# A graph network kernel whose first layer multiplies x by its weights ahead of the neighbour sum

## The chip, the cores and the metric

One core of a Trainium2 chip runs the kernel. The metric is the device time of one execution in microseconds (us). TensorE multiplies into PSUM, VectorE and ScalarE do the elementwise work, GpSimd and SyncE mostly issue DMAs. Each engine has a queue of its own, worked in order, and semaphores tie them together.

## The reference

There are N = 3125 nodes with 64 features and E = 53125 edges sorted by dst, each node with at least its own loop.

```python
# layer 0
h = x @ W.T
s, cnt = segment_sum(h[src], dst), segment_sum(1, dst)
x = layernorm(x + s / max(cnt, 1))
# layer 1: two rounds of message passing with a GRU cell
h = x
for t in range(2):
    a = concat([h[dst], h[src], e]) @ W_msg[t] + b_msg[t]
    act = segment_sum(a, dst) / deg
    h = gru_cell(act, h, W_ih[t], W_hh[t], b_ih[t], b_hh[t])
out = layernorm(x + h)
```

## The kernel before

Sums over neighbours are matrix products with the dense adjacency matrix A (source by destination), which the kernel builds in SBUF as float16 (`big`, read as `a3`). The nodes are 25 blocks of 125.

**Head.** SyncE and ScalarE load dst, src, the weights and x. VectorE finds where windows of edges start (`count`, `pointers`), GpSimd gathers the first windows of src and dst (`kwin0_in`), VectorE turns them into codes, TensorE transposes these. Two sets of GRU weights are multiplied together (`weights(0)`, `weights(1)`). The keys of all edges are stored to DRAM by ScalarE, and GpSimd gathers the later windows from them. `keep_clock` issues matmuls whose result nobody reads.

**Loop.** Twelve whole steps (`ITS`) and a half one build A and the sums of edge features. Step `it` covers 250 destinations, blocks 2*it and 2*it + 1. Its order is written out by hand, once per engine, in `build_step`. VectorE compares codes with a ramp (`one_hots`, six batches a step in a ring of three buffers, L686) and does the same for edges (`one_es`, L695); TensorE multiplies the one-hot matrices (`adjacency`, L1203), ScalarE copies each unit of four products from PSUM to `a3` (L1000). `edge_features` (L1214) sums edge features with ten windows of float32. In the same step the first layer's sum of step `it` - 1 is made: `gcn_sweep` (L1221) multiplies x, split into a high and a low float16 part (`xparts`), with the step's columns of A, in two pieces of 13 and 12 matmuls. ScalarE copies the sum (`gcn_sums`), `gcn_dense` (L1228) multiplies it by W, and `degrees` (L1236) counts edges. ScalarE takes both out (`gcn_out`). VectorE's queue also holds checks of the inputs (`checks`), most in steps 3 and 4, and GpSimd's holds the bias arithmetic (`bias`, steps 2 to 9).

VectorE may fill batch 2 of a step only when TensorE has consumed batch 5 of the step before; the next batches follow in the same way, three behind.

**Hand-over.** After the loop the first layer's result has features in rows. `gcn_back` (L1303) transposes it to nodes in rows, ScalarE scales it by 1/degree, GpSimd adds x, VectorE takes mean and variance (`gcn_stats`) and normalises (L751). Tile by tile (4 blocks) the result is split again for the next sums, transposed (L1358), and `two_sweeps` (L1294) multiplies it with two tiles' columns of A.

**Rounds.** Two rounds of seven tiles: a sweep of A, the mean (L737), dense products (L1343, L1347) and the GRU, then the final normalisation and the stores.

Of the kernel before, what the change touches and what calls it, by code (L numbers as in the profile page):

```python
# [26 lines left out]
P = 125  # L27
# [11 lines left out]
NT = 7  # L39
# [15 lines left out]
KW = 126  # L55

# [23 lines left out]
def build(nc, x, src, dst, e, w0, w_msg, b_msg, w_ih, w_hh, b_ih, b_hh, out):  # L80
# [3 lines left out]
    with ctx:  # L84
# [14 lines left out]
        work = sb("work", [128, 7630])  # L99
# [4 lines left out]
        onesb = sb("onesb", [128, 128], bf16)  # L104
        loscale = sb("loscale", [128, 1])
        eps_col = sb("eps_col", [128, 1])
        w0t = sb("w0t", [128, H])
# [41 lines left out]
        iota_k = take(128, bf16)  # L149
        iota_d = take(SD)  # L150
# [8 lines left out]
        xparts = take(NB * 2 * H, f16).rearrange("p (b f) -> p b f", b=NB)  # L159
        ering = take(SS * SC * H).rearrange("p (s c f) -> p s c f", s=SS, c=SC)  # L160
        gsum = more(STEP)
        estart_i = more(NS, i32)

# [41 lines left out]
        stats, bad, bad1, xsum = take(5), take(5), take(1), take(1)  # L205
        w0_in = take(2 * H)
# [8 lines left out]
        part_of = take(3)  # L215
        bpart = [take(4 * H, bf16) for _ in range(3)]
        bsel = take(4 * H)
# [19 lines left out]
        def back_bank(t):  # L237

            return bank((2, 3, 5, 2)[t // 2])[:, (t % 2) * 4 * H:(t % 2 + 1) * 4 * H]

        one_eb = one_e_flat.bitcast(bf16).rearrange("p (c n t) -> p c n t", c=SC, t=2)
# [17 lines left out]
        bias_ready, bias_c, bias_done = sem("bias_ready"), sem("bias_c"), sem("bias_done")  # L259
# [9 lines left out]
        esum_ready, esum_free = sem("esum_ready"), sem("esum_free")  # L269
# [4 lines left out]
        parts_ready = sem("parts_ready")  # L274
# [27 lines left out]
        def _(sp):  # L302
# [26 lines left out]
            def general():  # L329
# [3 lines left out]
                sp.wait_ge(gcn_used, ITS)  # L333
# [36 lines left out]
        def _(pool):  # L370
            pool.memset(dst_i[:, EC:EC + 1], N).then_inc(consts, 1)
            pool.memset(ones[:, :], 1.0).then_inc(consts, 1)
            pool.memset(onesb[:, :], 1.0).then_inc(consts, 1)
# [22 lines left out]
            pool.wait_ge(consts, 11)  # L396
# [3 lines left out]
            pool.wait_ge(consts, 14)  # L400
# [3 lines left out]
            pool.memset(bias3[:, :], 0.0).then_inc(rows_set, 1)  # L404
            pool.memset(rows_of[:, :], 0.0).then_inc(rows_set, 1)
# [47 lines left out]
            for j in range(1, 5):  # L453
                pool.wait_ge(ptrs_ready, 3 if j < 3 else 4)
# [4 lines left out]
            bc = Chain(pool, bias_c)  # L459
            tt = nc.gpsimd.tensor_tensor  # L460
            bf = bias_f[0:BR, :]

            def bias(it):

                if it == 2:
                    pool.wait_ge(ewin_in, 16)
                    pool.wait_ge(kwin0_in, 2 * 16)
                    pool.wait_ge(kwin_in, 4 * 16)
                    pool.wait_ge(bias_ready, 2)
                    pool.wait_ge(w_done, 3)  # L470
                    bc.done(tt(part_of[0:BR, :], ident[0:BR, 0:3], ident[0:BR, 32:BR], ALU.add))
                if it in (2, 3):
                    r = it - 2
                    rows = slice(32 * r, 32 * r + 3)
                    own = w_he[r][0:H, 0:2 * H]
                    bc.done(tt(own, own, wh_in[r][0:H, 0:2 * H], ALU.add))
                    bc.done(tt(bias_f[rows, 0:3 * H], bias_f[rows, 0:3 * H], bi_in[rows, :], ALU.add))
                    bc.done(tt(bias_f[rows, 0:2 * H], bias_f[rows, 0:2 * H], bh_in[rows, 0:2 * H], ALU.add))
                    bc.done(pool.tensor_copy(bias_f[rows, 3 * H:4 * H], bh_in[rows, 2 * H:3 * H]))
                if it in (4, 5, 6):  # L480
                    k = it - 4
                    bc.done(pool.tensor_copy(bpart[k][0:BR, :], bf))
                    if k < 2:
                        bc.done(tt(bf, bf, bpart[k][0:BR, :], ALU.subtract))
                if it in (7, 8, 9):
                    k = it - 7
                    to = bf if k else bsel[0:BR, :]
                    bc.done(tt(to, bpart[k][0:BR, :], part_of[0:BR, k:k + 1].to_broadcast([BR, 4 * H]), ALU.mult))
                    if k:
                        bc.done(tt(bsel[0:BR, :], bsel[0:BR, :], bf, ALU.add))  # L490
                if it == 9:
                    pool.tensor_copy(bias3[0:BR, :], bsel[0:BR, :]).then_inc(bias_done, 1)

            for it in range(1, ITS):
                load_windows(it, SS_SP, SS, True)
                bias(it)
# [987 lines left out]
```

## Time and profile before

| | us |
|---|---|
| median of 3 runs | 359.83 (359.53 to 360.46) |
| profiled execution | 360.86 |
| its span, first to last instruction | 359.1 |
| TensorE matmuls busy | 308.9 |
| VectorE busy | 223.1 |
| ScalarE busy | 151.3 |
| GpSimd busy | 57.8 |

The profile times every instruction of one execution. Busy times are averages over stages with different limits. TensorE's matmuls are pipelined: the duration of one (about 220 ns) is its latency, and its cost is the distance from its start to the next one's. TensorE runs at one of two clock levels, 1.2 or 2.4 GHz; the granted clock is 0.50 or 1.00 of full speed, and a mean over both in a stretch that has both. The clock's mean over the span is 0.907.

### The profile page before, as it was taken

How to read it: one execution, taken by the hardware profiler on the slowest of the kernel's cores; microseconds unless marked ns; L12 is line 12 of the kernel's file. 1: busy time of each engine (PE TensorE's matmuls, PEld its weight loads, DVE VectorE, ACT ScalarE, POOL GpSimd, SP SyncE). 2: the span in 40 equal slices, each digit the busy share in tenths (PEclk: the TensorE clock that was granted, in tenths of full speed). 3: DMA queues.
4: the chain of work that ended last, by engine and by line, in shares of the span. 5: the costliest groups of instructions: out<-in, count | busy, mean ns of one | idle time of the engine just before them, and what ended most of it. 6: DMA issues, size and time to landing. Idle time of an engine off the chain costs nothing.

```text
span 359.1 us, 7718 instructions
## 1 busy us (share of the span) xinstructions
PE 308.9 (86%) x2802; PEld 239.5 (67%) x2802; DVE 223.1 (62%) x545; ACT 151.3 (42%) x347; POOL 57.8 (16%) x111
## 2 busy tenths in 40 slices
PE   0854889998999999999999749969999899999840
PEld 0423888787989989888998734546666646666630
DVE  3667847779487779877883189552444454444583
ACT  1233343756547656665666466522222221111421
POOL 6602310512302110331010121201111000000001
PEclk9998558898589999999999867998999999999995
DMA  4560221332322533343332000000000000000022
GB/s 109 130 171 15 76 90 51 97 117 72 106 59 91 148 107 101 91 148 99 109 100 64 2 1 1 2 0 0 2 0 3 0 0 2 0 0 2 0 50 47
DMA packets 24562, 20.32 MB, mean 57 GB/s; under 512 B 9488, under 2 KB 23601, under 8 KB 24524
## 3 DMA queue, kind: packets, MB, share of 16 engines
q1 hardware_dynamic: 18544, 14.77, 14.8%
q0 software_dynamic: 1856, 3.80, 3.5%
q10 hardware_dynamic: 4124, 1.24, 1.5%
q8 instruction: 24, 0.39, 0.5%
q14 instruction: 14, 0.11, 0.1%
HBM read 18.78 MB, written 1.01 MB: 55 GB/s over the span
## 4 chain that ended last, share of the span: by engine, by line
PE 69%; DVE 17%; issue 4%; DMA 3%; ACT 3%; POOL 1%; PEld 0%; DVEq 0%; SPq 0%; PEldq 0%; ACTq 0%
PE PS L1214 19%; PE PS L1203 12%; PE PS L1294 11%; PE PS L1221 9%; PE PS L1343 5%; PE PS L1347 4%; DMA big<-in_dst,big 2%; PE PS L1358 2%; PE PS L1332 2%; DVE work L751 2%; PE PS L1236 1%; DVE rdeg L686 1%; DVE work L737 1%; ACT work L1112 1%; DMA big<-in_dst 1%
## 5 line engine op out<-in xcount | busy, mean ns | idle before, releaser
L1000 ACT ACTIVATE big<-PS 128x500 f16<-128x500 f32 (+2 forms) x163 | 83.5, 573 | 69.1 <-PE PS L1203 68.6
L686 DVE TENSOR_TENSOR rdeg<-work 128x1008 bf16<-128x1008 bf16 (+1 forms) x127 | 81.3, 686 | 37.6 <-PE PS L1203 36.6
L1294 PE MATMUL PS<-big,work 125*128 125x500 f16 (+1 forms) x350 | 70.9, 356 | 0.0
L1214 PE MATMUL PS<-work 128*64 128x25 f32 x1000 | 69.3, 226 | 0.0
L1214 PEld LDWEIGHTS PS<-work 128*64 128x64 f32 x1000 | 66.7, 149 | 2.8 <-issue 0.6
L1294 PEld LDWEIGHTS PS<-big,work 125*128 125x128 f16 x350 | 32.3, 97 | 33.0 <-issue 1.9
L1221 PE MATMUL PS<-big,work 125*128 125x250 f16 (+1 forms) x325 | 43.0, 290 | 1.3 <-DVEq L617 1.3
L1203 PE MATMUL PS<-rdeg 128*128 128x125 bf16 x401 | 35.3, 233 | 6.1 <-DVE rdeg L686 5.1
L811 DVE TENSOR_TENSOR work<-work,PS 125x256 f32<-125x256 f32 (+1 forms) x14 | 5.5, 392 | 52.1 <-ACT work L1112 51.9
L1221 PEld LDWEIGHTS PS<-big,work 125*128 125x128 f16 x325 | 32.7, 107 | 6.1 <-DVEq L617 1.7
L1203 PEld LDWEIGHTS PS<-rdeg 128*128 128x128 bf16 x401 | 26.6, 105 | 14.8 <-DVE rdeg L686 8.4
L436 POOL DMA_DIRECT2D work<-in_edge_attr x24 | 13.3, 556 | 114.8 <-PE PS L1214 113.9
L1343 PE MATMUL PS<-w_he,HE 128*125 128x256 f32 x100 | 30.0, 382 | 0.0
L1112 ACT ACTIVATE work<-PS 125x512 f32<-125x512 f32 (+1 forms) x14 | 7.7, 551 | 51.7 <-PE PS L1347 50.2
L1347 PE MATMUL PS<-w_ag,work 128*125 128x192 f32 x100 | 24.4, 326 | 0.0
L686 DVE TENSOR_TENSOR work<-work 128x1008 bf16<-128x1008 bf16 (+1 forms) x25 | 21.6, 864 | 0.0
L1347 PEld LDWEIGHTS PS<-w_ag,work 128*125 128x125 f32 x100 | 18.8, 188 | 2.9
L1203 PE MATMUL PS<-work,rdeg 128*128 128x125 bf16 x224 | 18.4, 230 | 2.1 <-DVE work L686 2.1
L1343 PEld LDWEIGHTS PS<-w_he,HE 128*125 128x125 f32 x100 | 18.0, 190 | 1.5 <-issue 0.2
L695 DVE TENSOR_TENSOR work<-work 128x500 f32<-128x500 f32 x25 | 18.6, 780 | 0.0
L1203 PEld LDWEIGHTS PS<-work,rdeg 128*128 128x128 bf16 x224 | 15.0, 104 | 3.2 <-DVE work L686 2.3
L534 POOL TENSOR_TENSOR HE<-HE,rdeg 64x500 f32<-64x500 f32 (+1 forms) x7 | 7.9, 1128 | 54.9 <-ACT rdeg L1051 54.9
(192 smaller groups left out, 308.9 us busy)
## 6 DMA issues: line engine op xcount, KB each, us to landing
work<-in_edge_attr SPq DMA_DIRECT2D x101, 128.0 KB, 2.2
work<-in_edge_attr POOLq DMA_DIRECT2D x24, 128.0 KB, 2.9
X<-in_x ACTq DMA_DIRECT2D x1, 781.2 KB
out<-work SPq DMA_DIRECT2D x1, 500.0 KB
out<-work SPq DMA_DIRECT2D x1, 250.0 KB
big<-in_dst SPq DMA_DIRECT2D x1, 207.5 KB
big<-in_src SPq DMA_DIRECT2D x1, 207.5 KB
key_scratch<-big ACTq DMA_DIRECT2D x1, 207.5 KB
```

Source lines behind the costliest of these rows:

```text
L436: pool.dma_start(ering[:, s, :, :], e[bass.ds(at, SWIN), :].rearrange("(p c) f -> p c f", c=SC)).then_inc(e_in[s], 16)
L534: nc.gpsimd.tensor_tensor(HE[H:128, cols], HE[H:128, cols], rdeg[H:128, cols], ALU.mult).then_inc(emean_ready, 1)
L686: v.tensor_tensor(two[:, 0:m, 0:KW].rearrange("p g (k t) -> p g k t", t=2), codes[:, bass.ds(it * SG + first, m), :].unsqueeze(2).to_broad ...
L695: v.tensor_tensor(one_e[:, k:k + 5, :, :], ecode[:, bass.ds(it * SS + k, 5), :].unsqueeze(3).to_broadcast([128, 5, SC, SD]), iota_d.unsque ...
L1000: act.activation(a3_unit(it, u, n), bank(UBANK[u % 5], n * P).rearrange("p (g s d) -> p s g d", g=n, d=GD), ACT.Copy).then_inc(unit_free, 1)
L1112: a.activation(rz[0:P, 0:n, :], gates[:, 0:n, 0:2 * H], ACT.Sigmoid).then_inc(rz_ready, 1)
L1203: ins = mm(bank(UBANK[u % 5])[:, k * P:k * P + P], one_lo[i % 3][:, g - first, :], one_hi[i % 3][:, g - first, 0:P], start=True, stop=True)
L1214: ins = mm(PS[H:128, 5, s * SD:(s + 1) * SD], ering[:, s, c, :], one_e[:, s, c, :], start=(c == 0), stop=(c == SC - 1))
L1221: ins = mm(bank(7, w), xparts[0:P, s, :], a3(i, s, 0, w)[0:P], start=(s == 0), stop=(s == NB - 1))
L1294: ins = mm(bank(S % 2, w), parts[S // NT][0:P, s, :], a3_tile(t, s)[0:P], start=(s == 0), stop=(s == NB - 1))
L1343: mm(PS[0:P, at, lo:lo + 4 * H], own, w_he[r][:, :], start=False, stop=False)
L1347: ins = mm(PS[0:P, at, lo:lo + 3 * H], mean, w_ag[r][:, :], start=False, stop=i % 2 == 1 or i == n - 1)
```

## The change

- **Weights first.** In step 0 TensorE transposes x (`x_tiles`), ScalarE copies it to `HE`, TensorE multiplies it by W and by 2048 W (`y_tiles`), ScalarE takes the high float16 part and VectorE the low one (`y_rest`) into `yparts`, whose last column is 1. `keep_clock` goes.
- **Sums by nodes.** `gcn_block` takes A's blocks as the stationary operand and `yparts` (129 columns) as the moving one: 50 matmuls a step for 25. The result has nodes in rows, with the degree in its last column. `gcn_dense`, `degrees`, `gcn_sums`, `gcn_out` and `gcn_back` go.
- **Normalised in the loop.** Two steps later VectorE adds the sum to x and takes its moments (`gcn_take`, ahead of batch 1), ScalarE the root (`gcn_std`, ahead of unit 4), VectorE the factors (`gcn_scale`, ahead of batch 5), ScalarE normalises (`gcn_norm`).
- **Moved.** All six `count`s stand ahead of the codes; the keys follow in pieces; SyncE stores them and holds its first edge windows until the first gathers have landed. The checks are spread over steps 3 to 9. The bias sums are made by TensorE within `weights`, their split by VectorE in steps 7 and 8, and GpSimd's part goes. `weights(1)` stands behind the transposes of the first codes.

```diff
@@ sync
             sp.wait_ge(estart_ready, 1)
+            sp.wait_ge(kwin0_in, 2 * 16)
             load_windows(0, 0, SS_SP, False)
+            sp.wait_ge(key_ready, 1)
+            sp.dma_start(key_dram.rearrange("(p c) -> p c", c=EC), key[0:P, :]).then_inc(key_out, 16)
@@ vector
+            for n in range(2, 6):
+                count(n)
+            pointers(1, 5)
...
+            def y_rest(t):
...
+                dve.wait_ge(yhi_ready, t + 1)
+                v.scalar_tensor_tensor(yparts[0:P, sl, H:2 * H], yparts[0:P, sl, 0:H], -LO, y[:, :, H:2 * H],
+                                       ALU.mult, ALU.add).then_inc(y_split, 1)
+            def gcn_take(i):
+                n = 2 if i < ITS else 1
+                sl = slice(2 * i, 2 * i + n)
+                S = bank(7, n * YW, P).rearrange("p (b f) -> p b f", b=n)
+                dve.wait_ge(gsum_ready, i + 1)
+                ch.add(v.tensor_scalar(rnode[0:P, sl], S[:, :, 2 * H], 1.0, None, ALU.max))
+                ch.done(v.tensor_scalar(gsum[0:P, 0:n, :], S[:, :, H:2 * H], 1.0 / LO, None, ALU.mult))
+                ch.add(v.reciprocal(rnode[0:P, sl], rnode[0:P, sl]))
+                v.tensor_tensor(gsum[0:P, 0:n, :], gsum[0:P, 0:n, :], S[:, :, 0:H], ALU.add).then_inc(gcn_done, 1)
+                dve.wait_ge(gcn_done, i + 1)
+                ch.wait()
+                for k in range(n):
+                    b = 2 * i + k
+                    ch.add(v.scalar_tensor_tensor(X0[0:P, b, :], gsum[0:P, k, :], rnode[0:P, b:b + 1], X0[0:P, b, :],
+                                                  ALU.mult, ALU.add))
+                ch.wait()
+                for k in range(n):
+                    ch.add(v.bn_stats(gst[0:P, k, :], X0[0:P, 2 * i + k, :]))
+                ch.wait()
+                for k in range(n):
+                    ch.add(v.bn_aggr(mv[0:P, 2 * i + k, :], gst[0:P, k, :]))
+                ch.wait()
+                dve.sem_inc(gvar_ready, 1)
+            def gcn_scale(i):
...
+                dve.wait_ge(gstd_ready, i + 1)
+                ch.done(v.reciprocal(rstd[0:P, sl], rstd[0:P, sl]))
+                ch.done(v.scalar_tensor_tensor(nmean[0:P, sl], mv[0:P, sl, 0], -1.0, rstd[0:P, sl], ALU.mult, ALU.mult))
+                dve.sem_inc(normed, 1)
...
+                if it >= 2 and i == 1:
+                    gcn_take(it - 2)
+                if it >= 2 and i == 5:
+                    gcn_scale(it - 2)
@@ vector, after the loop
+            gcn_take(ITS - 1)
+            gcn_scale(ITS - 1)
...
                 for t in range(NT):
...
-                    normalize(X0, blocks_of(t))
...
+                    gcn_rest(t)
+                    if t == 0:
+                        gcn_take(ITS)
+                    if t == 1:
+                        gcn_scale(ITS)
+                        split_rn(slice(0, NB))
                     if t == 3:
...
                         spread(0)
@@ scalar, after the loop
+            gcn_std(ITS - 1)
+            gcn_norm(ITS - 1)
...
                         a.activation(parts[0][0:P, sl, 0:H], X0[0:P, sl, :], ACT.Copy).then_inc(h_ready, 1)
                         if t >= 1:
                             hand_over(0, t - 1, gen)
+                        if t == 1:
+                            gcn_std(ITS)
+                        if t == 3:
+                            gcn_norm(ITS)
@@ tensor
             weights(0)
-            weights(1)
             pe.wait_ge(estart_ready, 1)
...
+            weights(1)
             pe.wait_ge(w_done, 3)
-            keep_clock(8)
...
+            def gcn_block(i, k):
+                if k == 0 and i:
+                    pe.wait_ge(gcn_done, i)
+                for s in range(NB):
+                    ins = mm(bank(7)[0:P, k * YW:(k + 1) * YW], a3(i, s, k * P, (k + 1) * P)[0:P], yparts[0:P, s, 0:YW],
                              start=(s == 0), stop=(s == NB - 1))
+                if k == 1 or i == ITS:
                     ins.then_inc(gsum_ready, 1)
...
+            def first_step():
+                edge_windows()
+                adjacency(0, 0, SG)
+                x_tiles(0)
+                adjacency(0, 1, SG)
+                y_tiles(0)
+                x_tiles(1)
+                adjacency(0, 2, SG)
+                y_tiles(1)
+                x_tiles(2)
+                adjacency(0, 3, SG)
+                y_tiles(2)
+                x_tiles(3)
...
+                edge_features(0, 0)
...
             def build_step(it, ng, ns):
                 adjacency(it, 0, ng)
...
                 adjacency(it, 1, ng)
...
+                gcn_block(it - 1, 0)
                 adjacency(it, 2, ng)
+                gcn_block(it - 1, 1)
                 adjacency(it, 3, ng)
...
                 edge_features(it, 0)
                 adjacency(it, 4, ng)
                 if ns > 5:
                     edge_features(it, 5)
                 adjacency(it, 5, ng)
-                degrees(it, ns // 5, prev)
```

## Rows read from the trace of the kernel before

**Rows 1.** Page, chain of work that ended last, share by engine.

```profile
PE 69%; DVE 17%; issue 4%; DMA 3%; ACT 3%; POOL 1%; PEld 0%; DVEq 0%; SPq 0%; PEldq 0%; ACTq 0%
```

**Rows 2.** Stretches: us; busy PE, PEld, DVE, ACT, POOL; clock; DMA share, GB/s.

```profile
65.27:79.43 14.16, 13.28 (x168) 11.59 (x168) 11.47 (x21) 8.45 (x19) 4.69 (x8) 0.88 0.35 103
79.43:96.16 16.73, 15.71 (x167) 13.97 (x167) 11.93 (x20) 9.31 (x21) 4.29 (x8) 0.74 0.34 102
...
169.19:180.97 11.78, 11.78 (x168) 10.65 (x167) 8.74 (x14) 7.50 (x18) 1.11 (x3) 1.00 0.43 126
...
192.76:201.19 8.43, 7.92 (x103) 7.01 (x102) 2.98 (x9) 5.49 (x14) 0.00 (x0) 1.00 0.01 2
201.19:231.58 30.39, 24.16 (x130) 15.59 (x131) 21.04 (x103) 17.64 (x59) 5.97 (x8) 0.78 0.00 1
231.58:359.10 127.52, 107.11 (x564) 69.43 (x562) 60.18 (x189) 27.96 (x55) 7.89 (x8) 0.95 0.03 7
```

**Rows 3.** Timeline of TensorE, step 11: start, us, line, operation, count.

```profile
182.57 1.57 PE L1221 MATMUL PS<-big,work 125*128 125x250 f16 x13
183.98 0.61 PE L1203 MATMUL PS<-work,rdeg 128*128 128x125 bf16 x8
...
186.28 2.34 PE L1214 MATMUL PS<-work 128*64 128x25 f32 x37
...
188.98 0.63 PE L1203 MATMUL PS<-rdeg 128*128 128x125 bf16 x8
189.54 2.51 PE L1214 MATMUL PS<-work 128*64 128x25 f32 x40
191.98 0.74 PE L1203 MATMUL PS<-work,rdeg 128*128 128x125 bf16 x10
192.56 0.59 PE L1236 MATMUL PS<-onesb,work 128*125 128x1 bf16 x8
```

**Rows 4.** Timeline of VectorE, a gate; in brackets idle time and its end.

```profile
49.00 0.68 DVE L686 TENSOR_TENSOR rdeg<-work 128x1008 bf16<-128x1008 bf16 x1 [4.28 <-PE PS L1203]
```

**Rows 5.** Timeline of VectorE, small operations.

```profile
20.52 0.23 DVE L599 TENSOR_SCALAR big<-big 125x128 f32<-125x128 int32 x1 [4.35 <-DMA big<-in_dst,big]
...
24.72 0.16 DVE L571 SCALAR_TENSOR_TENSOR big<-PS,big 125x1 f32<-125x1 f32 x1
...
83.39 0.60 DVE L659 TENSOR_SCALAR_CACHE_REDUCE big<-big 125x425 f32<-125x425 f32 x1
...
205.61 0.60 DVE L743 BATCH_NORM_STATS2 work<-X 125x6 f32<-125x64 f32 x4 [5.31 <-POOL X L529]
...
211.44 0.98 DVE L751 TENSOR_SCALAR X<-X,mv,rstd 125x64 f32<-125x64 f32 x4
```

**Rows 6.** Stretches at half clock, columns as in rows 2.

```profile
32.90:56.80 23.90, 19.00 (x159) 17.12 (x157) 17.50 (x33) 8.37 (x15) 4.00 (x4) 0.50 0.22 62
...
203.60:210.40 6.80, 6.15 (x42) 5.77 (x41) 4.47 (x26) 5.61 (x21) 2.88 (x4) 0.50 0.00 0
```

**Rows 7.** Timeline of TensorE, head and hand-over.

```profile
26.81 0.63 PE L1203 MATMUL PS<-rdeg 128*128 128x125 bf16 x8 [0.53 <-DVE rdeg L686]
...
53.54 2.89 PE L1221 MATMUL PS<-big,work 125*128 125x250 f16 x13 [1.29 <-DVEq L617]
...
202.59 4.42 PE L1303 MATMUL PS<-ident,HE 64*125 64x64 f32 x24 [1.40 <-issue]
...
222.54 0.59 PE L1358 MATMUL PS<-ident,X 125*64 125x125 f32 x4
...
224.66 0.59 PE L1358 MATMUL PS<-ident,X 125*64 125x125 f32 x4
```

**Rows 8.** Timeline of ScalarE, hand-over.

```profile
205.51 1.28 ACT L1056 ACT_TABLE_LOAD   x1
```

**Rows 9.** DMA issues: count, KB each where known, us to landing.

```profile
big<-in_dst,big POOLq DMA_INDIRECT x2, 7.5
big<-in_src,big POOLq DMA_INDIRECT x1, 4.6
```

More of the change, by code:

```diff
@@ L98, in build @@
         X0 = sb("X0", [128, NB, H])
[L99 removed]
+        work = sb("work", [128, 7566])
         ident = sb("ident", [128, 128])
@@ L214, in build @@
         bias_f = take(4 * H)
-        part_of = take(3)
-        bpart = [take(4 * H, bf16) for _ in range(3)]
-        bsel = take(4 * H)
+        bpart = take(4 * H, bf16)
+        brest = take(4 * H)
         take = carve(big)
@@ L457, in _ @@
                                         ).then_inc(kwin_in, 16)
[L459 to L494, printed above, removed]
+            with pool.Fori(1, ITS) as it:
                 load_windows(it, SS_SP, SS, True)
-                bias(it)
-            pool.wait_ge(bias_done, 1)
             def general():
@@ L524, in usual @@
             def usual():
-                for t in range(NT):
-                    blks = blocks_of(t)
-                    sl = slice(blks[0], blks[-1] + 1)
-                    pool.wait_ge(gscaled, t + 1)
-                    nc.gpsimd.tensor_tensor(X0[0:P, sl, :], X0[0:P, sl, :], gout[t % 2][0:P, 0:len(blks), :], ALU.add
-                                            ).then_inc(gadded, 1)
                 for t in range(NT):
@@ L967, in _, with weights @@
             act.wait_ge(w0t_ready, 1)
-            act.activation(w0t[:, :], bank(6, H), ACT.Copy, scale=loscale[:, 0:1]).then_inc(w_done, 1)
-            for r in range(2):
+            act.activation(w0t[:, 0:H], bank(6, H), ACT.Copy)
+            act.activation(w0t[:, H:2 * H], bank(6, H), ACT.Copy, scale=LO).then_inc(w_done, 1)
+            def weights(r):
                 act.wait_ge(wp_ready, r + 1)
-                act.activation(bias_f[32 * r:32 * r + 3, 0:3 * H], bank(5)[32 * r:32 * r + 3, 3 * H:6 * H], ACT.Copy
+                act.activation(bias_f[32 * r:32 * r + 3, :], bank(5)[32 * r:32 * r + 3, 3 * H:7 * H], ACT.Copy
                                ).then_inc(bias_ready, 1)
@@ L982, in _, with x_back, y_high, gcn_std @@
                                ).then_inc(codes_twice, 1)
-            act.wait_ge(x_in, 16)
-            act.activation(xparts[0:P, :, 0:H], X0[0:P, :, :], ACT.Copy).then_inc(xhigh_ready, 1)
+            weights(1)
+            def x_back(t):
+                w = len(blocks_of(t)) * P
+                act.wait_ge(xt_ready, t + 1)
+                act.activation(HE[0:H, TILE * t:TILE * t + w], bank(7, w, H), ACT.Copy).then_inc(xt_copied, 1)
+            def y_high(t):
+                blks = blocks_of(t)
+                n, sl = len(blks), slice(blks[0], blks[-1] + 1)
+                act.wait_ge(yps_ready, t + 1)
+                act.activation(yparts[0:P, sl, 0:H], bank(4, n * 2 * H, P).rearrange("p (b f) -> p b f", b=n)[:, :, 0:H],
+                               ACT.Copy).then_inc(yhi_ready, 1)
+            def gcn_std(i):
+                sl = slice(2 * i, min(2 * i + 2, NB))
+                act.wait_ge(gvar_ready, i + 1)
+                act.activation(rstd[0:P, sl], mv[0:P, sl, 1], ACT.Sqrt, bias=eps_col[0:P, 0:1]).then_inc(gstd_ready, 1)
+            def gcn_norm(i):
+                act.wait_ge(normed, i + 1)
+                for b in range(2 * i, min(2 * i + 2, NB)):
+                    ins = act.activation(X0[0:P, b, :], X0[0:P, b, :], ACT.Identity, bias=nmean[0:P, b:b + 1],
+                                         scale=rstd[0:P, b:b + 1])
+                ins.then_inc(h0_ready, 1)
             def more_codes(it, u):
-                for k, (at, dst2, codes, lo, hi) in enumerate((((1, 10), lo2, lo_i, P, NG), ((1, 12), hi2, hi_c, P, NG))):
+                for k, (at, dst2, codes, lo, hi) in enumerate((((1, 12), lo2, lo_i, P, NG), ((2, 2), hi2, hi_c, P, NG))):
                     if (it, u) == at:
```

386 lines of the change are left out of this document (178 added, 208 removed).

## The prediction

> **What bounds the kernel now.** I read the chain of work that ended last first: TensorE carries 69% of the span and VectorE 17% [rows 1]. Then I cut the span at the points where VectorE waits for the last adjacency matmul of a step (once per step, seen on VectorE's own timeline [rows 4]), and read busy times and clock for each stretch [rows 2]. I call such a point a gate. The gate of step 1 is at 49.00, that of step 2 at 65.27, of step 10 at 169.19, of step 12 at 192.76; the loop ends at 201.19, the first tile mean of the rounds starts at 231.58, the end is 359.1. Undisturbed steps last 11.78 us and TensorE is busy for all of it; VectorE needs 8.74 us of it and idles 3.04 [rows 2]. Steps 2 and 3 take 14.16 and 16.73 [rows 2], because of a missing operand and a half clock. The stretch from 201.19 to 231.58 is a hand-over in which VectorE is busy 21 of 30.4 us, with waits passed from engine to engine.
>
> **Rounds after 231.58 (127.52 us [rows 2]).** Their code doesn't change; I carry them at the same time.
>
> **A loop step on TensorE.** Spacing counts here, from start to start. Ten adjacency matmuls take 0.58 (58 ns each); the eight degree matmuls that follow take 0.59, until the next step begins, of which about 0.1 is a semaphore wait that stays: minus 0.5. The dense product sits inside the edge features; 40 of these with it take 188.98 - 186.28 = 2.70, and without it 40 take 2.44 (191.98 - 189.54, where the second half of a step ends): minus 0.25 [rows 3]. The old sweep takes 1.41 for 13 matmuls, 108 ns each, 2.71 for 25. The new one is 50 matmuls of 129 columns with 125 columns of adjacency as weights. A 125-column moving operand costs 58 ns with a 128-column load beneath it; a 125-column load with one moving column costs 0.59/8 = 74 ns with the wait in it, about 62 without [rows 3]. If load and matmul overlap as they do in the adjacency rows, one costs the larger of the two, 63 ns: 3.15 a step, plus 0.44. If they don't overlap it is 62 + 54 = 116 ns: 5.8, plus 3.1. I take the first, since the sweep's own loads vanish under its matmuls. Step: 11.78 - 0.5 - 0.25 + 0.44 = **11.5 us** (upper bound 14.1).
>
> TensorE: Matmul & The Clock Gate, LDWEIGHTS, in the Trainium skill gives a weight load as columns/1.2 ns, 104 ns for 125 columns. By it the 50 loads would take 5.2 us and the step 13.5; this trace's degree rows, 125-column loads at 74 ns at most, don't bear it out.
>
> **The same step on VectorE.** New are gcn_take and gcn_scale, on VectorE's in-order queue ahead of the one-hot batches 1 and 5, for which TensorE waits. Priced by the nearest small operations [rows 5]: the maximum of two columns 0.16 and beside it a 128-element scale from PSUM 0.26; reciprocal 0.1 and the sum 0.3; two multiply-adds of 64 columns at 0.25 (four normalisations take 0.98), 0.5; two bn_stats at 0.15 and a wait, 0.35; two bn_aggr the same: 2.0. gcn_scale is two small ones with waits, 0.4. So 8.74 + 2.4 = **11.1 us** without checks. Bounds for the 2.4: 1.7 with no wait in it, 3.0 if each of the 12 costs 0.25. Checks cost as their like does (0.60 for 425 elements with a sum [rows 5], the others by their elements): step 2 carries 1.1 (high codes), steps 3 to 9 about 1.0, 1.6, 1.35, 1.35, 1.3, 0.65, 0.55. VectorE then wants 12.2, 12.2, 12.7, 12.5, 12.5, 12.5, 11.8 and 11.7. Each is above 11.5, so **VectorE sets steps 2 to 9**: 98.1, plus 0.3 for the Sqrt table, 1.28 us on ScalarE [rows 8] of which the slack of ScalarE (7.5 of 11.78 busy [rows 2]) hides most. The bias additions leave GpSimd for VectorE (they are in the 1.3 and 0.65); what they cost VectorE from GpSimd goes, which the undisturbed step already leaves out. TensorE now idles about 0.8 us a step, and step 3 of before shows what that can do: TensorE was idle for 1.02 of 16.73 us, and the mean clock was 0.74 [rows 2]. A half clock costs little while VectorE is the later one; I add 2 us. Steps 2 to 9: **100.4**, against 103.92: -3.5. Steps 10 and 11 have no checks; TensorE sets them at 11.5: -0.6. The last half step loses its dense product, a wait for it of 0.7 and degrees, and gains 0.44: 8.43 to 7.5, -0.9.
>
> **The head (to the gate of step 1, 49.00).** VectorE waits until 20.52 for the second gather of the first windows [rows 5], which ran beside SyncE's edge windows; these now wait for it. From issue to landing the gathers from dst took 7.5, the one from src, ahead of the windows, 4.6 [rows 9]: 2.9 less gives 17.6. The gain may be nothing. VectorE, which now does four more counts ahead, is free by then. The codes take 2.4, the transposes and copies 1.0, to 21.0. Behind them TensorE makes the second set of weights, now with 20 matmul passes for 6 (about 4.1 us instead of 2.4), ScalarE copies for 1.0, and TensorE waits for that: first adjacency at about 25.5, against 26.81 [rows 7]. The key's store goes from ScalarE's queue to SyncE's, behind the first eight windows, and delays no window that is due; the gathers behind it on GpSimd are due in step 1. Step 0 then adds 25 transposes of x and 24 products (128 columns, float32) and takes away the waits of 2.1 and 3.6 for VectorE. At full clock: windows 0.65, adjacency 2.9, edges 4.9, transposes 25 x 0.155 = 3.9 (four take 0.59 with their latency [rows 7]), products 24 x 0.22 = 5.3 (an estimate from the 256-column products of the rounds, 0.44 each), 17.7, with 1 us of waits for copies: 44. At half clock: 1.0 + 5.95 + 8.8 + 6.3 + 10.3 = 32.3: 57.6. Which holds? The granted clock was 1.0 to 32.90 behind wide matmuls issued only to hold it, which now go; it stayed at 0.50 from 32.90 to 56.80 although TensorE was busy for 19.0 of these 23.9 us, and rose only behind the wide sweep at 53.54 [rows 6, 7]. Step 0 has no wide matmul, but long runs of products without holes; I take a rise midway: **51**, +2.0. Step 1: 16.27 now, of which 1.3 is a hole ahead of the sweep [rows 7] and some 3 the half clock; after, 11.5 + 0.65 key windows + 0.25 for the last block of x + 0.6 of half clock = **13.0** (12.4 to 16.4): -3.3.
>
> TensorE: Matmul & The Clock Gate, Part 4, in the Trainium skill says that the full clock does not engage for transposes. The trace agrees where it can be seen: behind 24 transposes at 202.59 the clock was 0.50 to 210.40 [rows 6, 7]. By that rule step 0 would lean to 57.6; it is the second rival below.
>
> **The hand-over (30.39).** Gone are transposes back, scaling, adding on GpSimd, statistics and normalising of seven tiles. Left: from the loop's end ScalarE copies edge sums, waits for gcn_scale of the last full step and normalises it (1.6 us, now queued ahead of its branch of 0.8), then the first copy: TensorE starts at 2.95. Tile 0's transposes and the last block's sweep end at 6.9 at half clock. gcn_take (2.0) and Sqrt end at 9.3, and ScalarE's copies of tile 2 are queued behind that, while TensorE does tile 1 and its two sweeps to 10.7. From there TensorE sets the pace with 2.12 per tile [rows 7], five more tiles, the spread and the last block, to **22.6**: -7.8. At full clock 20.5; with copies late 25.
>
> **Sum.** +2.0 - 3.3 - 3.5 - 0.6 - 0.9 - 7.8 = -14.1. On the profiled execution's 360.86 (span 359.1 and 1.8 around it) that is 346.8; the median of the runs is 1.0 lower, so I predict **346**.
>
> **Rivals.**
> (a) The forecast, VectorE bound in the loop and half clock for part of step 0: 346, alone 341 to 351. Chance 0.37.
> (b) Half clock through step 0 and into step 1: +6.6 and +3.4, **356**. For it: the stretch 32.90 to 56.80. Against: far fewer holes. 0.23.
> (c) VectorE does not bind, because the small operations overlap (TensorE then keeps 11.5 in steps 2 to 9: 92, so 338), or step 0 runs at full clock (339). For it: VectorE's 3.04 idle. 0.25; with both, 331.
> (d) Slower: TensorE's holes before adjacency batch 1 bring the clock down in each of the eight steps, ahead of the narrow edge features. Price: steps 2 and 3 of before, mean 15.4 [rows 2]; 8 x 15.4 = 123.6 for 100.4: **369**. It decides from about 14 us a step. Against: a slower TensorE closes the holes itself. 0.09.
> (e) The 125-column load is not hidden: 14.1 for steps 1 to 11 and half of it in the last: +2.6 + 12.4 + 5.2 + 1.4, **368**. 0.06.
>
> The range takes in (a), (b), nearly all of (c) and the bounds of the step's cost: **333 to 361**. This kernel's measurement tells 0.3%, about 1.1 us, from no change. Faster 0.82, within 0.04, slower 0.14.
>
> **What would show it.** Gates 12.2 to 12.7 apart in steps 2 to 7, with VectorE idle near zero and TensorE waiting for it; 11.5 apart in steps 10 and 11. New sweep: 63 ns from start to start (116 for e). The clock's rise in step 0 before 40 (a), after 58 (b). From loop end to the first mean 22.6. I am wrong if the VectorE idle at the gate survives, if the clock is half in more than two stretches of the loop, or if the rounds take other than 127.5.

## The result and the profile after

The changed kernel takes **374.69 us** (median of four runs, 372.27 to 376.31) against 359.96 for the kernel before (359.53 to 360.46): a ratio of 1.040, with a 95% interval of 1.034 to 1.047. It is 14.7 us slower where 14 us less were forecast. The profiled execution took 375.83 us, its span is 374.2 (359.1 before). Executions of the kernel before fall in two groups, 352.0 to 354.6 us (8 of the 43 taken beside the experiments) and 358.7 to 362.1 us, and the four taken here, the profiled one and all medians given for this kernel below lie in the upper one.

First the page of the changed kernel: busy times, and the chain that ended last by engine.

```profile
PE 319.7 (85%) x3034; PEld 255.9 (68%) x3034; DVE 228.6 (61%) x616; ACT 149.7 (40%) x327; POOL 36.7 (10%) x85
...
PE 68%; DVE 15%; ACT 9%; issue 3%; DMA 3%; POOL 0%; DVEq 0%; SPq 0%; ACTq 0%; PEldq 0%
```

ScalarE holds 9% of the chain where it held 3% [rows 1]: the first sign that what TensorE waits for has changed.

To see where the time went I cut both traces at the first adjacency matmul of each step. The stretches of the changed kernel, with columns as in [rows 2] (us; busy PE, PEld, DVE, ACT, POOL with counts; clock; DMA share, GB/s), are step 0, steps 1, 3, 7 and 10, the last half step, the hand-over to the first tile mean, and the rounds:

```profile
29.87:62.81 32.94, 32.41 (x204) 28.08 (x205) 13.72 (x25) 11.72 (x25) 6.16 (x6) 1.00 0.20 56
62.81:80.63 17.82, 15.40 (x186) 14.37 (x187) 12.20 (x26) 7.16 (x16) 0.85 (x2) 1.00 0.14 38
...
95.24:109.06 13.82, 12.74 (x180) 12.14 (x181) 11.73 (x31) 7.76 (x18) 0.91 (x3) 0.88 0.35 105
150.19:162.60 12.41, 11.45 (x182) 10.72 (x183) 11.81 (x33) 7.65 (x18) 0.82 (x3) 1.00 0.36 104
187.43:201.24 13.81, 12.73 (x180) 12.13 (x181) 10.86 (x27) 7.76 (x18) 1.07 (x3) 0.88 0.34 99
214.98:224.00 9.02, 8.37 (x115) 8.09 (x115) 3.95 (x17) 5.90 (x15) 0.00 (x0) 0.81 0.01 2
224.00:246.27 22.27, 16.95 (x106) 10.29 (x106) 7.75 (x23) 10.35 (x28) 1.24 (x1) 0.92 0.00 1
246.27:374.20 127.93, 107.31 (x564) 69.70 (x562) 60.34 (x189) 27.84 (x55) 7.83 (x8) 0.94 0.03 7
```

The clock record of this execution begins at 72.4, so the 1.00 of the first two lines is no reading. What the clock was there stands in TensorE's own durations, below.

| stretch | before | after | change |
|---|---|---|---|
| start to first adjacency matmul | 26.8 | 29.9 | +3.1 |
| step 0 | 22.8 | 32.9 | +10.1 |
| step 1 | 16.1 | 17.8 | +1.7 |
| steps 2 to 11 | 127.5 | 134.4 | +6.9 |
| last half step | 7.4 | 9.0 | +1.6 |
| loop end to first mean | 31.0 | 22.3 | -8.7 |
| rounds | 127.5 | 127.9 | +0.4 |

The sum is +15.1, the difference of the spans. The hand-over gave what was forecast. The loop and the head took it back and more. Undisturbed steps were 11.8 long before; now a step lasts 12.4 (150.19:162.60), and seven of the ten steps 2 to 11 last 13.7 to 14.6, each with a half clock of about 3.4 us in it (95.24:109.06, mean clock 0.88), worth 1.3 us. Before, only the first three of these ten steps were longer than the rest.

**The loop.** The timelines of the changed kernel at a step's end, TensorE first, then ScalarE, then VectorE (start, us, instruction, in brackets the idle time ahead of it and what ended it):

```profile
197.82 2.32 PE L1252 MATMUL PS<-work 128*64 128x25 f32 x37
200.07 0.74 PE L1222 MATMUL PS<-work,rdeg 128*128 128x125 bf16 x10
201.24 0.39 PE L1222 MATMUL PS<-rdeg 128*128 128x125 bf16 x4 [0.43 <-ACT big L1042]
202.28 1.44 PE L1222 MATMUL PS<-rdeg 128*128 128x125 bf16 x12 [0.65 <-ACT big L1042]
```

```profile
200.51 0.59 ACT L1042 ACTIVATE big<-PS 128x500 f16<-128x500 f32 x1 [1.93 <-PE PS L1222]
200.99 0.76 ACT L1021 ACTIVATE X<-X,nmean,rstd 125x64 f32<-125x64 f32 x2
201.65 0.84 ACT L1042 ACTIVATE big<-PS 128x500 f16<-128x500 f32 x2
```

```profile
200.85 0.68 DVE L716 TENSOR_TENSOR rdeg<-work,rdeg 128x1008 bf16<-128x1008 bf16 x1 [1.58 <-PE PS L1222]
```

The adjacency matmuls of the next step begin in the two PSUM banks that units 10 and 11 of this step have just filled, so TensorE waits at once for ScalarE's copies of them. Two things make this late: there are no degree matmuls any more between the last unit and the next step (0.59 in [rows 3]), and gcn_norm, 0.76 on ScalarE, stands ahead of the copy of unit 11. The holes are 0.43 and 0.65. VectorE, the forecast's bound, meanwhile idles for 1.58 at the gate. The waits between 110 and 200 say the same (engine, line waited for: us in total, times, longest). The changed kernel:

```profile
PE PS L1222 <- ACT big L1042: 6.7, 12, 0.7
PEld PS L1222 <- ACT big L1042: 5.8, 7, 0.8
DVE rdeg L716 <- PE PS L1222: 4.9, 7, 1.2
```

The kernel before has no row in which the adjacency matmuls wait for ScalarE's copies of units, and one of small waits of their weight loads:

```profile
PEld PS L1203 <- ACT big L1000: 1.2, 7, 0.2
```

**The head.** VectorE and TensorE of the changed kernel up to step 1:

```profile
19.27 0.23 DVE L550 TENSOR_SCALAR big<-big 125x128 f32<-125x128 int32 x1 [3.05 <-DMA big<-in_dst,big]
...
28.53 1.28 DVE L716 TENSOR_TENSOR rdeg<-work,rdeg 128x1008 bf16<-128x1008 bf16 x2 [5.13 <-PEq L1474]
```

```profile
22.09 0.64 PE L1182 MATMUL PS<-big 128*128 128x128 f32 x2
...
28.45 1.08 PE L1270 MATMUL PS<-ident,big 125*128 125x125 f32 x4 [1.36 <-ACT w_ag L988]
29.87 1.02 PE L1222 MATMUL PS<-rdeg 128*128 128x125 bf16 x8 [0.34 <-DVE rdeg L716]
...
33.06 2.07 PE L1242 MATMUL PS<-w0t,HE 64*125 64x128 f32 x8
...
43.64 4.46 PE L1252 MATMUL PS<-work 128*64 128x25 f32 x40
...
61.41 1.26 PE L1222 MATMUL PS<-work,rdeg 128*128 128x125 bf16 x10
```

The gather landed 1.25 earlier than before (19.27 for 20.52 [rows 5]), not 2.9. VectorE was then free at 23.4 and could have made one-hots, but waited 5.13 for TensorE's credit (L1474), which stands in TensorE's queue behind both sets of weights (22.09 to 26.9) and ScalarE's copies. And step 0 ran wholly at half clock: 40 edge matmuls take 4.46, for 2.51 at full clock [rows 3]. It is nearly without holes (busy 32.41 of 32.94), and yet TensorE's durations show half clock until 72.4.

### The profile page after: what moved, and what is told of

It reads as the page before. It is cut to its first block, busy times and chain, and to the rows that moved or that the text cites. A ratio compares the mean times of both kernels' runs of the same rounds, so it can differ in the third digit from the quotient of the medians.

```text
span 374.2 us, 8301 instructions
## 1 busy us (share of the span) xinstructions
PE 319.7 (85%) x3034; PEld 255.9 (68%) x3034; DVE 228.6 (61%) x616; ACT 149.7 (40%) x327; POOL 36.7 (10%) x85
## 3 DMA queue, kind: packets, MB, share of 16 engines
q1 hardware_dynamic: 18674, 14.99, 14.1%
q10 hardware_dynamic: 3994, 1.03, 1.3%
## 4 chain that ended last, share of the span: by engine, by line
PE 68%; DVE 15%; ACT 9%; issue 3%; DMA 3%; POOL 0%; DVEq 0%; SPq 0%; ACTq 0%; PEldq 0%
PE PS L1252 16%; PE PS L1261 12%; PE PS L1222 11%; PE PS L1336 9%; PE PS L1377 5%; PE PS L1381 4%; ACT big L1042 3%; PE PS L1242 3%; ACT X L1021 2%; PE PS L1392 2%; DVE rdeg L716 2%; DMA big<-in_dst,big 2%; DVE work L782 1%; PE PS L1366 1%; PE PS L1233 1%
## 5 line engine op out<-in xcount | busy, mean ns | idle before, releaser
L716 DVE TENSOR_TENSOR rdeg<-work,rdeg 128x1008 bf16<-128x1008 bf16 (+1 forms) x127 | 81.9, 684 | 20.8 <-PE PS L1222 11.8
L1252 PEld LDWEIGHTS PS<-work 128*64 128x64 f32 x1000 | 64.1, 145 | 3.2 <-issue 0.9
L1336 PEld LDWEIGHTS PS<-big,work 125*128 125x128 f16 x350 | 31.9, 96 | 32.0 <-issue 0.3
L1222 PE MATMUL PS<-rdeg 128*128 128x125 bf16 x401 | 38.8, 250 | 15.3 <-ACT big L1042 10.8
L1261 PE MATMUL PS<-work,big 125*125 125x129 f16 x625 | 51.1, 251 | 0.0
L1261 PEld LDWEIGHTS PS<-work,big 125*125 125x125 f16 x625 | 49.6, 168 | 0.0
L1222 PEld LDWEIGHTS PS<-rdeg 128*128 128x128 bf16 x401 | 29.5, 113 | 21.2 <-ACT big L1042 8.4
L835 DVE TENSOR_TENSOR work<-work,PS 125x256 f32<-125x256 f32 (+1 forms) x14 | 5.5, 392 | 52.2 <-ACT work L1126 52.1
L437 POOL DMA_DIRECT2D work<-in_edge_attr x24 | 13.1, 545 | 149.0 <-PE PS L1252 145.6
L716 DVE TENSOR_TENSOR work<-work,rdeg 128x1008 bf16<-128x1008 bf16 (+1 forms) x25 | 18.5, 740 | 0.0
L726 DVE TENSOR_TENSOR work<-work,rdeg 128x500 f32<-128x500 f32 x25 | 15.8, 672 | 0.0
L587 DVE SCALAR_TENSOR_TENSOR work<-work,PS 125x256 f16<-125x256 f16 (+1 forms) x7 | 2.7, 391 | 21.3 <-ACT work L1008 21.3
```

The lines of the kernel that those rows point to most:

```text
L437: pool.dma_start(ering[:, s, :, :], e[bass.ds(at, SWIN), :].rearrange("(p c) f -> p c f", c=SC)).then_inc(e_in[s], 16)
L716: v.tensor_tensor(two[:, 0:m, 0:KW].rearrange("p g (k t) -> p g k t", t=2), codes[:, bass.ds(it * SG + first, m), :].unsqueeze(2).to_broad ...
L726: v.tensor_tensor(one_e[:, k:k + 5, :, :], ecode[:, bass.ds(it * SS + k, 5), :].unsqueeze(3).to_broadcast([128, 5, SC, SD]), iota_d.unsque ...
L1222: ins = mm(bank(UBANK[u % 5])[:, k * P:k * P + P], one_lo[i % 3][:, g - first, :], one_hi[i % 3][:, g - first, 0:P], start=True, stop=True)
L1252: ins = mm(PS[H:128, 5, s * SD:(s + 1) * SD], ering[:, s, c, :], one_e[:, s, c, :], start=(c == 0), stop=(c == SC - 1))
L1261: ins = mm(bank(7)[0:P, k * YW:(k + 1) * YW], a3(i, s, k * P, (k + 1) * P)[0:P], yparts[0:P, s, 0:YW], start=(s == 0), stop=(s == NB - 1))
```

## The experiments

Each edit is to the changed kernel, one excepted. The kernel before gave medians of 360.3 to 360.8 beside them. The changed kernel was not measured again; its 374.69 was taken beside a median of 359.96 for the kernel before.

**1. gcn_norm away from the end of the step.** Theory: the holes at the step's end are ScalarE's, and gcn_norm makes the larger one. Rival: they are what the forecast had, VectorE's.

```diff
-                if it >= 2 and u == (11 if it < ITS else 6):
+                if it >= 2 and u == (8 if it < ITS else 6):
```

> ScalarE's normalisation in the loop stands ahead of unit 8 instead of unit 11. Theory A (TensorE waits at each step boundary for ScalarE's copies of units 10 and 11, the second one behind the two normalisations, and that hole of 1.5 us brings the clock down for 3.4 us): the second hole of 0.87 goes, the first of 0.65 stays, steps come down from 13.7 to 11.5 to 12.0, the kernel to about 357. Theory B (VectorE sets the loop, as I forecast): nothing changes, 374.

Measured: 362.3 (359.73 to 364.44), 12.4 less than the changed kernel. Steps 2 to 11 lasted 13.1, 11.8, 12.5, 12.4, 12.2, 12.8, 12.7, 11.8, 11.8 and 11.8: 122.8 in all for 134.4, and the clock fell nowhere in them. The expected 357 was missed, as the steps with checks stayed above 12.0. TensorE's holes around the step at 141, and the waits between 110 and 200:

```profile
141.22 0.79 PE L1222 MATMUL PS<-rdeg 128*128 128x125 bf16 x8 [0.43 <-ACT big L1042]
142.65 0.51 PE L1222 MATMUL PS<-rdeg 128*128 128x125 bf16 x6 [0.64 <-DVE rdeg L716]
```

```profile
PEld PS L1222 <- DVE rdeg L716: 5.0, 10, 0.8
...
PE PS L1222 <- ACT big L1042: 2.9, 7, 0.4
PE PS L1222 <- DVE rdeg L716: 2.2, 7, 0.6
```

The shortest steps take 11.8 for 12.4, 0.6 less, which is the second hole; the rest of the 11.6 us in steps 2 to 11 is mostly clock. Behind ScalarE's hole VectorE's comes to light, in the steps with checks, as forecast. The head is unchanged, and here the clock record covers it:

```profile
28.00:62.30 34.30, 33.44 (x208) 28.70 (x209) 15.04 (x27) 11.76 (x25) 6.15 (x6) 0.50 0.19 54
```

The clock was half from 15.3 to 69.9.

**2. Rotating banks as well.** With step and unit counted through, the next step starts in a bank that was freed long ago.

```diff
-                    bank(UBANK[u % 5], ...
+                    bank(UBANK[(it * SU + u) % 5], ...
-                        pe.wait_ge(unit_free, it * SU + (5 + (u - 4 if u > 4 else u - 2 if u < 3 else u - 7)))
+                        pe.wait_ge(unit_free, it * SU + u + 1)
```

> As e1, and the five PSUM banks of the adjacency units rotate on across the step boundary, so that a step's first units no longer use the banks of the last step's last ones. Theory A: both holes go, a step on TensorE is 10.9 and VectorE's 11.1 plus its checks come next: steps of 11.1 to 12.6, the kernel at 350 to 354. Theory B: as the kernel after the change, 374.

Measured: 362.45 (359.24 to 363.87): no better than experiment 1, and not the 350 to 354 expected. Steps 10 and 11 fell to 11.4 and 11.3, so ScalarE's wait is gone and the forecast's 11.5 for TensorE alone was near. But two steps took 15.9 and 15.4. The clock was half from 80.9 to 87.7 and from 115.0 to 125.2, and where the first of these began TensorE also waited 2.07 for VectorE's one-hots: what the rotation gave in the short steps went there.

**3. Rotating banks alone, gcn_norm left at unit 11.**

> The kernel after the change with only the rotating banks; the normalisation stays ahead of unit 11. If the reuse of banks 0 and 1 across the step boundary is what makes the normalisation's place harmful, both holes go here too, and the time is that of e2, 359 to 364. If the normalisation holds TensorE in another way (through unit_free ahead of the new sweep), a hole of up to 1 us moves to the first gcn_block and the time stays at 368 or more.

Measured: 360.63 (360.12 to 361.59), 14.1 less than the changed kernel, beside 360.54 for the kernel before. Steps 2 to 11: 13.1, 11.9, 12.3, 12.4, 12.2, 13.0, 12.5, 11.9, 11.9, 11.9, with no fall of the clock. Against the expectation, ScalarE's hole is still there in steps without checks, one batch later and alone (TensorE's timeline); in those with checks VectorE's has taken its place, 1.42 at the most:

```profile
189.47 0.74 PE L1222 MATMUL PS<-work,rdeg 128*128 128x125 bf16 x10
190.06 0.98 PE L1222 MATMUL PS<-rdeg 128*128 128x125 bf16 x12
191.69 0.40 PE L1222 MATMUL PS<-rdeg 128*128 128x125 bf16 x4 [0.65 <-ACT big L1042]
```

Either edit alone shortens the step by 0.5 to 0.6, and with either the clock stayed up. It isn't that TensorE no longer idles: 0.43 and 0.64 follow each other at 141 in experiment 1, much as 0.43 and 0.65 do at 201 in the changed kernel.

**4. The kernel before, with two of eight degree matmuls from step 1 on.** The degrees that it computes are then of a part of the edges only. Theory: the degree matmuls cover ScalarE's copies. Rival: they are plain cost on TensorE.

```diff
+                cs = SC if it == 0 else 1
-                    for c in range(SC):
+                    for c in range(cs):
```

> The kernel before with two of the eight degree matmuls left in steps 1 to 12 (its degrees, and so its output, are then wrong; 6 x 62 ns of TensorE less per step). If these matmuls cover ScalarE's copies of units 10 and 11, the 0.37 us a step comes back as a wait for ScalarE ahead of the next step's first batch, steps stay at 11.8, and the time is that of before within 1 us, or longer if the clock falls behind it. If nothing is covered, steps are 11.4 and the kernel is 4 us faster.

Measured: 360.48 (353.47 to 360.77), beside 360.54: nothing gained. Steps stay at 11.8. TensorE's timeline and the waits between 110 and 200:

```profile
190.04 0.74 PE L1203 MATMUL PS<-work,rdeg 128*128 128x125 bf16 x10
190.62 0.23 PE L1237 MATMUL PS<-onesb,work 128*125 128x1 bf16 x2
191.21 1.36 PE L1203 MATMUL PS<-rdeg 128*128 128x125 bf16 x16 [0.36 <-ACT big L1000]
```

```profile
PE PS L1203 <- ACT big L1000: 2.4, 7, 0.4
```

Six matmuls of 0.06 went and a wait of 0.36 came, one to one. This is the forecast's "minus 0.5" for the degrees, taken alone.

**5. TensorE's credit at the head of its queue,** ahead of all weights, where the changed kernel has it at L1474, behind them.

```diff
+            pe.sem_inc(unit_ready, UCREDIT)
-            pe.sem_inc(unit_ready, UCREDIT)
```

> TensorE grants the one-hot buffers (its increment of unit_ready by 6) at the start of its queue instead of behind both sets of weights. If VectorE's idle of 5.1 us until 28.5 is this credit, the first one-hots start at 23.5 and step 0 is no longer held by them at 29.9 and 32.1: 1.0 to 2.5 us earlier, about 372.5, and not more, as TensorE waits until 28.45 for ScalarE's copies of the second weights in any case.

Measured: four runs of 373.9, 360.2, 362.14 and 359.47. The profiled one is the first: VectorE's one-hots begin at 22.85 instead of 28.53, step 1 begins at 61.1 instead of 62.8 (-1.7), and the loop has the same 13.7 us steps. Of the 1.7, some 0.6 is the gather, which landed at 18.69 here for 19.27, as early as in experiments 1 and 3 without the credit. Experiment 1, whose head is otherwise the same, began step 1 at 62.3: the credit is worth about 1.2.

The other three executions are some 12 us below the first, and none was profiled. Two things could give as much: a loop without falls of the clock (experiment 1), or a step 0 at full clock (experiments 6 and 7). Their mean clocks, 0.927 to 0.936, come to 46 to 53 us at half clock, as in the four executions of the changed kernel (0.931 to 0.943, 42 to 52 us), whose loop has falls. Three executions each of experiments 1 and 3 have 0.961 to 0.983, 12 to 28 us. That speaks for the full clock in step 0, but the profiles begin to record the clock at different times, so it isn't shown.

**6. The 20 wide matmuls back** that the change had dropped with the first step's waits, eight ahead of step 0, six behind each of its first two batches (426 columns each, the result unused).

```diff
+            keep_clock(8)
...
+                keep_clock(6)
...
+                keep_clock(6)
```

> The twenty wide matmuls that hold the clock come back in step 0 (8 ahead, 6 behind batch 0, 6 behind batch 1). They cost 20 x 0.18 = 3.6 us at full clock. If the half clock of step 0 comes from their loss, the clock is full from about 31 on for some of step 0, which at full clock takes 18 instead of 33 us: 374 becomes 362 to 368. If the transposes and products don't hold it, the clock falls again within 4 to 7 us and the kernel is at 374 to 377.

Measured: 364.68 (363.79 to 365.93). Step 0 took 22.3 in place of 32.9, and began 1.8 later, behind the eight:

```profile
31.66:54.00 22.34, 21.26 (x218) 18.26 (x216) 11.75 (x22) 11.49 (x25) 6.07 (x6) 1.00 0.28 79
```

The loop stayed as in the changed kernel, 13.7 to 14.0 us where the clock fell. The clock record begins at 34.1 here; experiment 7 has it from 12.4 on.

**7. Eight wide matmuls only, ahead of step 0, and the early credit.**

> The kernel after the change with the early credit and only the eight wide matmuls ahead of step 0, not the twelve within it. If the clock, once full, holds through the products and transposes of step 0, step 0 lasts 18 to 21 us and the next step starts at 50 to 53, as in e4 or sooner. If it falls within step 0, the next step starts at 56 to 60.

Measured: 363.12 (358.65 to 368.36). Step 0 took 19.8, and began at 31.9; the loop kept its seven falls of the clock. The stretch of the same length as the half-clock one of [rows 6], and some of TensorE's rows in it:

```profile
32.90:56.80 23.90, 20.03 (x230) 17.50 (x229) 12.84 (x24) 14.12 (x32) 5.79 (x6) 1.00 0.23 67
```

```profile
28.20 3.10 PE L1199 MATMUL PS<-big 125*125 125x426 f16 x8 [1.26 <-ACT w_ag L988]
...
35.24 0.62 PE L1240 MATMUL PS<-ident,X 125*64 125x125 f32 x4
...
42.94 1.14 PE L1249 MATMUL PS<-w0t,HE 64*125 64x128 f32 x8
...
46.90 2.51 PE L1259 MATMUL PS<-work 128*64 128x25 f32 x40
```

Eight product matmuls (two for each block of x) take 1.14 where they took 2.07, 40 edge matmuls 2.51 where they took 4.46. Once up, the clock stayed up through 20 us of transposes, small products and edge matmuls, the same instructions through which it had not risen in experiment 1. What it is about these eight matmuls that brings it up was not varied.

**8. Experiments 1, 2, 5 and 6 together.**

> Normalisation at unit 8, rotating banks, early credit and the wide matmuls in step 0, together. From e2's 361: 10 us for the clock of step 0 (e4) and 1 for the credit: 350 to 352. If the loop is set by VectorE after step 1, its steps are 11.4 to 12.7 as in e2.

Measured: 350.92 (350.87 to 351.11), below both kernels: the kernel before had 354.58 to 362.01 beside it. Step 0 21.3, step 1 16.7, no fall of the clock in steps 2 to 11.

**9. The same, with two queues rearranged.** In step 1 y_rest(6), for which VectorE waited 2.90 with the one-hots behind it, goes one batch later; in the hand-over ScalarE's gcn_std moves behind one more tile (it had waited 3.23 for VectorE's gcn_take), and so do ScalarE's spread and VectorE's gcn_scale.

```diff
+                if at == (1, 2):
                     y_rest(6)
-                        if t == 1:
+                        if t == 2:
                             gcn_std(ITS)
-                        if t == 4:
+                        if t == 5:
                             spread(0)
```

> As e5, and two waits moved: VectorE's low part of the last block of x behind one-hot batch 1 of step 1 (a hole of 2.4 us on TensorE), and in the hand-over ScalarE's Sqrt of the last block one tile and its copy of the first spread one tile later (holes of 1.4 and 2.2 us). If all three holes were on the path: 4 to 6 us below e5, 345 to 347. If the tiles behind wait for ScalarE anyway: no more than 2 us.

Measured: 348.54 (344.23 to 351.58), where 345 to 347 was expected with all three waits on the path. The profiled execution had step 1 at 15.2 and the hand-over at 20.3, but the clock was half from 69.5 to 76.3 and from 103.6 to 113.9, as in experiment 2.

**10 and 11. From there, gcn_norm back at unit 11; or the rotation taken out again.** What do the two loop edits do once the head is mended?

> As e6, with the normalisation back ahead of unit 11; the banks rotate. e9 and e2 differ in this alone, and e9's steps ran without a fall of the clock. If that is the normalisation's doing, this kernel is at 345 to 347 with little spread; if it is the phase at which holes meet the clock's samples, it spreads like e6, 344 to 352.

> As e6 without the rotating banks: a hole of 0.6 stays at each step boundary, for ScalarE's copies of units 10 and 11. If VectorE sets the steps with checks and TensorE only the others, it costs 0.3 to 0.5 in the four steps without checks and nothing elsewhere: 1 to 2 us over e6's undisturbed 344, so 345 to 348. If the hole adds to VectorE's steps, 350 or more.

Measured: with gcn_norm at unit 11 349.65 (347.57 to 351.86); without the rotation 347.04 (346.32 to 351.89). The kernel before beside them: 360.25 (352.56 to 361.94). With the banks rotated the place of gcn_norm makes no difference that these runs can tell. The spreads overlap with experiment 9's too, so no order of the three is shown, only that rotation is not needed: in the profiles, steps 2 to 11 with a small hole at their boundaries sum to 122.8 without the rotation, and to 125.9 in experiment 9, with shorter steps and two falls of the clock.

**12. The best of it:** experiment 1, the early credit, the eight wide matmuls of experiment 7 and the queues of experiment 9, without rotation.

> As e12 with eight wide matmuls ahead of step 0 and none within it. e13's first whole step starts 2.3 us ahead of e4's, which issues twelve more; if the clock holds through step 0 here too, the kernel is 2.3 us below e12's 347: 344.5 to 345. If the holes of step 1 then meet the clock otherwise, up to 350.

Measured: **344.85** (six runs, 341.96 to 348.53) against 360.81 beside it (352.54 to 362.12): 4.4% below the median of the kernel before, 2.2% below its shortest execution. Step 0, step 1 and the hand-over of its profile:

```profile
31.90:52.20 20.30, 19.31 (x204) 16.94 (x203) 11.32 (x21) 11.60 (x25) 6.34 (x6) 0.96 0.28 79
52.20:67.00 14.80, 14.36 (x187) 13.22 (x188) 11.58 (x25) 7.22 (x16) 0.89 (x2) 0.83 0.18 48
...
196.80:216.50 19.70, 17.19 (x107) 10.28 (x106) 8.00 (x23) 10.29 (x28) 1.24 (x1) 0.91 0.00 1
```

The expected 344.5 to 345 was met, but not by its mechanism. Step 1 did begin 1.3 ahead of experiment 11's profile (52.2 for 53.5), but the clock was half from 50.4 to 57.3, and step 2 began only 0.2 ahead (66.96 for 67.18). Most of the 2.7 between the two profiles lies in the rounds, 126.1 for 127.9, where experiment 11 had one fall of the clock more. That was luck.

Eight matmuls and six changes of place lie between 374.69 and 344.85, 30 us.

## Why the prediction was wrong

**What held.** The hand-over from loop end to the first mean took 22.3 for 22.6, in part by luck: tile 1's two sweeps ended at 8.1 for 10.7, and two waits of TensorE for ScalarE (1.03 and 1.84), which the forecast had not named, took that back. The rounds kept their time. The new sweep goes at 58 ns per matmul, from the row of 25 of them and the next one's start:

```profile
192.61 1.63 PE L1261 MATMUL PS<-work,big 125*125 125x129 f16 x25
194.07 0.39 PE L1222 MATMUL PS<-rdeg 128*128 128x125 bf16 x4
```

(194.07 - 192.61)/25 = 0.058, where 63 ns was taken: rival (e) is out. The page TensorE: Matmul & The Clock Gate of the Trainium skill, LDWEIGHTS, has a load take its columns/1.2 ns, by which 104 ns is the estimate for each load of 125 columns alone; the 58 ns from one such matmul to the next decide against it here. gcn_take measured 2.0 on VectorE, from 195.93 to 197.99, the forecast's figure:

```profile
195.93 0.15 DVE L596 TENSOR_SCALAR rnode<-PS 125x2 f32<-125x2 f32 x1
...
197.99 1.28 DVE L716 TENSOR_TENSOR rdeg<-work,rdeg 128x1008 bf16<-128x1008 bf16 x2
```

**The loop step, "minus 0.5" for the degrees, failed.** The working took the degree matmuls as cost on TensorE because TensorE was busy for all 11.78 us of a step. It did not ask what they covered. Experiment 4 shows it: without six of the eight TensorE waits for ScalarE's copy of the units whose banks it needs next.

**"The slack of ScalarE (7.5 of 11.78 busy)" failed with it.** The forecast said this of the Sqrt table, and gave gcn_norm no term at all: a mean over the step stood for ScalarE's slack at every place in it. Its 0.76 stands between two copies for which TensorE waits, where ScalarE has no slack. Together the two made the step 12.4 where 11.5 was forecast for TensorE. VectorE was indeed the later one in steps with checks, but only once ScalarE's hole was gone: steps 2 to 11 then sum to 122.8 (experiment 1) and 123.3 (experiment 3), against 123.4 forecast (100.4 and twice 11.5). The sum agrees partly by luck: it held 2 us for a half clock that did not come, and steps without checks took 11.8, not 11.5.

**Rival (d) had the mechanism at the wrong engine and the wrong price.** The clock did fall beside holes in step after step; they were ScalarE's, at the boundary, and a fall cost 1.3 us a step (13.7 less 12.4), not 2.9. Taking away one of the two holes ended the falls (experiments 1 and 3), but holes of like size without a fall show that they are not the whole cause. It stood at a chance of 0.09. Its argument against, that a slower TensorE closes the holes itself, held only in part: the fall came behind the hole and lasted 3.4 us whatever followed.

**The head, "I take a rise midway", failed by most of what is missing.** Step 1 began at 62.8, for 51 (a gate, which before the change lay 0.6 ahead of the step's first matmul). At half clock throughout the working had 57.6, so rival (b) was the right case here, and it too was short: step 0 itself took 32.9 against 32.3 worked out, and 25.5 and 32.3 make 57.8. Inside the 32.3 two misses partly cancel: at half clock a product takes 0.50 (four from 33.06 to 35.06) for the 0.43 assumed, a transpose 0.21 (four from 35.06 to 35.90) for 0.25. The step began at 29.9 and not at 25.5. The forecast's own parts, 21.0, 4.1 and 1.0, make 26.1 and not 25.5. Of the rest, the gather is 1.7 late (landed 19.27 for 17.6), of which the codes and transposes behind it win back 0.6 (22.1 for 21.0); about 0.6 lies with the weights (some 4.7 for 4.1), and some 2 with ScalarE's copies and the four transposes of edge windows behind them, which the forecast had counted within step 0. The credit's place in the queue was worth about 1.2 (experiment 5). And the wide matmuls were dropped from the sum at no price of their own, although the clock had been full behind them, by a row of the kernel before:

```profile
26.10:32.90 6.80, 4.19 (x38) 3.23 (x38) 4.48 (x9) 2.13 (x4) 2.55 (x2) 1.00 0.09 22
```

Experiments 6 and 7 give 10.6 and 13.1 us of step 0 back, for a start some 2 us later; 0.5 of the 13.1 is the credit's.

The Trainium skill, TensorE: Matmul & The Clock Gate, Part 4, was cited for full clock not engaging for transposes. The trace agrees in so far as the clock did not rise in step 0 (0.50 in experiment 1). Experiment 7 adds that 25 transposes among other work do not take a full clock away.

**Step 1, 13.0, was 17.8.** Half clock to 72.4, and a hole of 1.99 in which TensorE waits for one-hots that stand behind y_rest(6) on VectorE:

```profile
66.51 1.02 PE L1222 MATMUL PS<-rdeg 128*128 128x125 bf16 x8 [1.99 <-DVE rdeg L716]
...
65.05 0.22 DVE L587 SCALAR_TENSOR_TENSOR work<-work,PS 125x64 f16<-125x64 f16 x1 [2.90 <-ACT work L1008]
```

The forecast named no wait in step 1. With y_rest(6) one batch on and the head mended, step 1 takes 13.7 to 15.2 (experiments 9 to 12).

**The sum.** Forecast -14.1: head and step 1 -1.3, steps 2 to 11 -4.1, last half step -0.9, hand-over -7.8. Measured +15.1: +14.9, +6.9, +1.6, -8.7, and +0.4 in the rounds.

## What to carry to other kernels

Before an instruction on the busiest engine is counted as saved, find what another engine does beneath it; if that must end before the next instruction, the saving is a wait of the same length. A small operation put on a half-idle engine is free only where nobody waits for what is queued behind it, so price it at its place and not against the mean. Work issued to hold a clock is paid back by what follows it: price its removal by that.

## What was not expected of the hardware

Through the same work the clock kept the level that it came with. In step 0 of experiment 1 it started half and stayed half (TensorE busy 33.44 of 34.30 us); in experiment 7 eight wide matmuls had gone ahead, it rose at 32.9, and it stayed full for 23.9 us.

A step with less than 1.1 us of TensorE idle at its boundary (0.43 and 0.65) went with a fall of the clock of some 3.4 us right behind it, seven times in ten. Holes of the same size brought none in steps 7 to 9 of the same execution, nor in experiments 1 and 3. In experiment 2, with shorter steps, there were two falls, of 6.8 and 10.2 us, one with a hole of 2.07 where it began and one with nothing longer than 0.70 in its step. What tells these apart isn't settled: idle time alone does not, and whether the length of a step does was not tested by itself.
